# Projected pairwise products on eight cores: loads of A and W held back, pair 0 stored in three parts, fewer matmuls

## The chip, the cores and the metric

The kernel runs on all 8 cores of one Trainium2 chip. Each core takes 64 of the 512 batch rows and shares nothing with the others. The metric is the device time of one execution, in microseconds, of the slowest core. A traced run also gives the span of every core, from its first to its last instruction.

## The reference

Inputs are float32: A and B of shape (512, 32, 64) and W of shape (32, 64, 64). What is computed:

```
proj = jnp.einsum('bfe,fde->bfd', inputs_A, W)
p = proj[:, :, None, :] * inputs_B[:, None, :, :]
return p.reshape(B_, F_ * F_, E_)
```

So each of the 32 features of A is projected by its own 64x64 matrix, and every projected row is multiplied element by element with each of the 32 feature rows of B. The output has 1024 rows of 64 values for each batch row: per core 16.78 MB are written, and 1.57 MB are read.

## The kernel before, in words

The 32 features of A are taken as 16 pairs j. One product (a call of `multiply`) is one pair: it has two features h, and all of B. The 128 partitions are 64 batch rows twice; the lower half holds features 0 to 15 of B, the upper half features 16 to 31 (G = 16 each). A product reads the projection from PSUM (`ps_proj`, broadcast over B's features) and B from `head_sb`, and writes 128 x 2048 values, 1 MB, into `products_sb`. Every product has its own place there, so no buffer is used twice.

A projection is a 64x64 matmul on one quarter of TensorE (rows of a feature, columns of a half). Since both halves of the partitions need the same projection, each feature is multiplied twice with the same A and W, once into each half: four matmuls a pair (L85 to L101), 64 in all. A float32 matmul shows in the trace as two MATMUL rows and two LDWEIGHTS rows, hence 128 and 128.

Each engine has its own program, and only semaphores order them:

- SP issues four loads in a row, with no waits: `head` (A and W of pair 0 and four features of B), `b_rest` (the other twelve), `aw_near` (A and W of pairs 1 to 3) and `aw_far` (pairs 4 to 15). Then it waits for all stores.
- TensorE works in four groups (`GROUPS`): pair 0, pairs 1 to 3, 4 to 7, 8 to 15. It waits for `head`, `aw_near` and `aw_far` ahead of the first three, and signals `proj_ready` at each group's end.
- VectorE multiplies in the order of `PIECES`: pair 0 in two pieces (4 features of B, then 12, the second waiting for `b_rest`), then one product a pair. It waits for `proj_ready` where a group begins.
- ScalarE's queue stores each piece as soon as `products_ready` has counted it (L75 to L80): 256 KB, 768 KB, and fifteen times 1 MB.
- GpSimd does nothing but four small memsets at the start.

Loads travel on DMA queue q1 and stores on q10; both are served by the core's 16 DMA engines, each of which carries 8 of the 128 partitions of every transfer.

Of the kernel before, what the change touches and what calls it, by code (L numbers as in the profile page):

```python
# [1 line left out]

# [2 lines left out]

F32 = mybir.dt.float32
ALU = mybir.AluOpType

CORES = 8
P = 128  # L10
E = 64
PSUM_BANK = 512

G = 16
HEAD_G = 4
PAIRS = 16
ROWS = 64


PIECES = [(0, 0, HEAD_G), (0, HEAD_G, G)] + [(j, 0, G) for j in range(1, PAIRS)]


GROUPS = (range(0, 1), range(1, 4), range(4, 8), range(8, 16))


def piece_spans():

    spans, at = [], 0  # L30
    for _, g0, g1 in PIECES:
        spans.append((at, at + 2 * (g1 - g0) * E))
        at = spans[-1][1]
    return spans


def projected_pairwise_products(nc, head, b_rest, aw_near, aw_far, out):
    SPANS = piece_spans()
    NEAR = aw_near.shape[1]
    AW = ROWS + E  # L40

    with ExitStack() as ctx:  # L42
        def sb(name, shape):
            return ctx.enter_context(nc.sbuf_tensor(name, shape, F32))

        def sem(name):
            return ctx.enter_context(nc.semaphore(name))


        head_sb = sb("head_sb", [P, AW + G * E])  # L50
        aw_sb = sb("aw_sb", [P, PAIRS - 1, AW])
        products = sb("products_sb", [P, SPANS[-1][1]])

        ps_proj = ctx.enter_context(nc.psum_tensor("ps_proj", [P, len(GROUPS), 2, PSUM_BANK], F32))

        head_loaded = sem("head_loaded")
        b_rest_loaded = sem("b_rest_loaded")
        aw_near_loaded = sem("aw_near_loaded")
        aw_far_loaded = sem("aw_far_loaded")
        proj_ready = sem("proj_ready")  # L60
        products_ready = sem("products_ready")
        stored = sem("stored")

        block = ctx.enter_context(nc.Block())

        @block.sync
        def _(sp):
            in_head = AW + HEAD_G * E
            sp.dma_start(head_sb[:, 0:in_head], head[:, :]).then_inc(head_loaded, 16)  # L69
            sp.dma_start(head_sb[:, in_head:], b_rest[:, :]).then_inc(b_rest_loaded, 16)  # L70
            sp.dma_start(aw_sb[:, 0:NEAR, :], aw_near[:, :, :]).then_inc(aw_near_loaded, 16)
            sp.dma_start(aw_sb[:, NEAR:, :], aw_far[:, :, :]).then_inc(aw_far_loaded, 16)
            sp.wait_ge(stored, 16 * len(PIECES))

        @block.scalar  # L75
        def _(act):
            for n, (a, z) in enumerate(SPANS):
                act.wait_ge(products_ready, n + 1)
                place = out[a * P:z * P].rearrange("(p c) -> p c", p=P)
                act.dma_start(place, products[:, a:z]).then_inc(stored, 16)  # L80

        @block.tensor
        def _(pe):
            for q, pairs in enumerate(GROUPS):
                if q == 0:  # L85
                    pe.wait_ge(head_loaded, 16)
                elif q == 1:
                    pe.wait_ge(aw_near_loaded, 16)
                elif q == 2:
                    pe.wait_ge(aw_far_loaded, 16)  # L90
                for k, j in enumerate(pairs):
                    for h in range(2):
                        rows = slice(h * E, (h + 1) * E)
                        if j == 0:
                            a, w = head_sb[rows, 0:ROWS], head_sb[rows, ROWS:AW]
                        else:
                            a, w = aw_sb[rows, j - 1, 0:ROWS], aw_sb[rows, j - 1, ROWS:AW]
                        for half in range(P // ROWS):
                            last = nc.tensor.matmul(  # L99
                                ps_proj[half * ROWS:(half + 1) * ROWS, q, h, k * E:(k + 1) * E],  # L100
                                a, w, start=True, stop=True)  # L101
                last.then_inc(proj_ready, 1)

        @block.vector
        def _(dve):
            def multiply(n, q, k):
                _, g0, g1 = PIECES[n]
                a, z = SPANS[n]
                shape = [P, 2, g1 - g0, E]
                proj = ps_proj[:, q, :, k * E:(k + 1) * E].rearrange("p h (o e) -> p h o e", o=1)  # L110
                b = head_sb[:, AW + g0 * E:AW + g1 * E].rearrange("p (o g e) -> p o g e", o=1, e=E)
                nc.vector.tensor_tensor(  # L112
                    products[:, a:z].rearrange("p (h g e) -> p h g e", h=2, e=E),
                    proj.to_broadcast(shape), b.to_broadcast(shape),
                    ALU.mult).then_inc(products_ready, 1)

            n = 0
            for q, pairs in enumerate(GROUPS):
                dve.wait_ge(proj_ready, q + 1)
                for k, j in enumerate(pairs):  # L120
                    while n < len(PIECES) and PIECES[n][0] == j:
                        if n == 0:
                            dve.wait_ge(head_loaded, 16)
                        elif n == 1:
                            dve.wait_ge(b_rest_loaded, 16)
                        multiply(n, q, k)
                        n += 1


# [40 lines left out]
```

## Time and profile before

| | us |
|---|---|
| median of 2 runs (60.93 to 61.07) | 61.0 |
| the profiled execution's own time | 60.98 |
| its longest span (core 5) | 59.2 |
| spans of the other cores | 57.7 to 58.7 |
| VectorE busy on core 5 | 35.5 |
| TensorE busy on core 5 | 4.3 |

The profiled execution takes 60.98 us, 1.8 us more than its longest span; that is the part of the time outside the first and the last instruction. In the views by window a DMA share of 1.00 means that all 16 DMA engines are at work, so one engine alone is a share of 0.06.

### The profile page before, as it was taken

Reading aid. Unit: us, or ns where it says so; the run is one execution under the profiler, and the core shown is the slowest. Engines: PE = TensorE matmul, PEld = TensorE weight load, DVE = VectorE, ACT = ScalarE, POOL = GpSimd, SP = SyncE. Lnnn points to the kernel's source line nnn. Section 1 sums busy time; section 2 is a strip of 40 time slices with the busy share of each in tenths; the row PEclk is TensorE's granted clock in tenths of the full one; section 3 lists DMA queues with packets and bytes.
Section 4 is the critical chain, followed back from the end, with each engine's and each line's share of the span. In section 5 each row is a group of like instructions: output and inputs, shape, how many; then the busy total and the mean of one; then the engine's idle time right before and its main releaser. Section 6 shows DMA issues by size and latency. Waiting matters only on the chain.

```text
span 59.2 us, 323 instructions; the slowest of 8 cores (57.7 to 59.2 us)
## 1 busy us (share of the span) xinstructions
PE 4.3 (7%) x128; PEld 3.7 (6%) x128; DVE 35.5 (60%) x17; POOL 0.2 (0%) x4
## 2 busy tenths in 40 slices
PE   0030418910000000000000000000000000000000
PEld 0020408900000000000000000000000000000000
DVE  0006979999999999999999999995000000000000
POOL 1000000000000000000000000000000000000000
DMA  0789999799999999999999999999999999999100
GB/s 0 164 174 251 332 350 421 328 404 388 354 349 349 376 343 349 354 354 354 338 349 371 354 343 354 349 343 349 349 365 349 376 349 343 343 365 321 72 22 11
DMA packets 3025, 18.37 MB, mean 310 GB/s; under 512 B 336, under 2 KB 592, under 8 KB 1104
## 3 DMA queue, kind: packets, MB, share of 16 engines
q10 hardware_dynamic: 2448, 16.78, 79.6%
q1 hardware_dynamic: 576, 1.57, 9.8%
q8 instruction: 1, 0.02, 0.1%
HBM read 1.57 MB, written 16.78 MB: 310 GB/s over the span
## 4 chain that ended last, share of the span: by engine, by line
DVE 52%; DMA 9%; DVEq 4%; PE 2%; SPq 1%; issue 0%
DVE products_sb L112 52%; DMA aw_sb<-aw_near 9%; DVEq L42 4%; PE ps_proj L99 2%; SPq L70 1%; SPq L69 1%
## 5 line engine op out<-in xcount | busy, mean ns | idle before, releaser
L112 DVE TENSOR_TENSOR products_sb<-ps_proj,head_sb 128x2048 f32<-128x2048 f32 (+2 forms) x17 | 35.5, 2156 | 5.3 <-PE ps_proj L99 4.8
L99 PE MATMUL ps_proj<-aw_sb 64*64 64x64 f32 x120 | 3.8, 315 | 4.0 <-DMA aw_sb<-aw_near 2.5
L99 PEld LDWEIGHTS ps_proj<-aw_sb 64*64 64x64 f32 x120 | 3.4, 220 | 4.4 <-DMA aw_sb<-aw_near 2.7
L99 PE MATMUL ps_proj<-head_sb 64*64 64x64 f32 x8 | 0.5, 339 | 3.8 <-DMA head_sb<-head 3.8
L99 PEld LDWEIGHTS ps_proj<-head_sb 64*64 64x64 f32 x8 | 0.3, 203 | 3.8 <-DMA head_sb<-head 3.8
L140 POOL MEMSET const-bfloat16-1.0<- 128x1 bf16 x1 | 0.1, 101 | 0.0
L140 POOL MEMSET const-uint8-127<- 128x1 uint8 x1 | 0.1, 101 | 0.0
L140 POOL MEMSET const-float32-0.0<- 128x1 f32 x1 | 0.1, 98 | 0.2 <-issue 0.2
L140 POOL MEMSET const-float32-1.0<- 128x1 f32 x1 | 0.1, 98 | 0.0
## 6 DMA issues: line engine op xcount, KB each, us to landing
products<-products_sb ACTq DMA_DIRECT2D x15, 1024.0 KB, 12.2
aw_sb<-aw_far SPq DMA_DIRECT2D x1, 768.0 KB, 7.0
products<-products_sb ACTq DMA_DIRECT2D x1, 768.0 KB, 4.3
head_sb<-b_rest SPq DMA_DIRECT2D x1, 384.0 KB, 4.4
products<-products_sb ACTq DMA_DIRECT2D x1, 256.0 KB, 4.8
head_sb<-head SPq DMA_DIRECT2D x1, 192.0 KB, 3.0
aw_sb<-aw_near SPq DMA_DIRECT2D x1, 192.0 KB, 5.1
```

What stands on the lines that cost most here:

```text
L42: with ExitStack() as ctx:
L69: sp.dma_start(head_sb[:, 0:in_head], head[:, :]).then_inc(head_loaded, 16)
L70: sp.dma_start(head_sb[:, in_head:], b_rest[:, :]).then_inc(b_rest_loaded, 16)
L99: last = nc.tensor.matmul(ps_proj[half * ROWS:(half + 1) * ROWS, q, h, k * E:(k + 1) * E], a, w, start=True, stop=True)
L112: nc.vector.tensor_tensor(products[:, a:z].rearrange("p (h g e) -> p h g e", h=2, e=E), proj.to_broadcast(shape), b.to_broadcast(shape), A ...
L140: nc = bacc.Bacc("TRN2", target_bir_lowering=False, num_devices=CORES)
```

## The change

It does four things.

1. A and W of pairs 1 to 15 come in three loads in place of two: `near` (pairs 1 and 2), `mid` (3 to 7) and `far` (8 to 15). SP issues `mid` after the first product is done and `far` after the second; before, both stood in the queue from the start.
2. Pair 0 is multiplied and stored in three pieces in place of two: features 0 to 3, 4 to 9 and 10 to 15 of B.
3. GpSimd, once `mid` has landed, copies A of its five pairs twice side by side (`mid_twice`), and the same for the eight pairs of `far`. TensorE then projects a feature with one matmul of 128 columns of A in place of two of 64. This holds for 13 pairs; pairs 0 to 2 stay as they were.
4. The groups of projections are now pair 0, pairs 1 and 2, pairs 3 to 7 and pairs 8 to 15.

```diff
-PIECES = [(0, 0, HEAD_G), (0, HEAD_G, G)] + [(j, 0, G) for j in range(1, PAIRS)]
-GROUPS = (range(0, 1), range(1, 4), range(4, 8), range(8, 16))
+HEAD_G = 4
+PIECES = ([(0, 0, 2, 0, 4), (0, 0, 2, 4, 10), (0, 0, 2, 10, 16)]
+          + [(j, 0, 2, 0, G) for j in range(1, PAIRS)])
+HEAD, NEAR, MID, FAR = range(0, 1), range(1, 3), range(3, 8), range(8, 16)
+GROUPS = (HEAD, NEAR, MID, FAR)
+MID_AFTER, FAR_AFTER = 1, 2
...
-            sp.dma_start(aw_sb[:, 0:NEAR, :], aw_near[:, :, :]).then_inc(aw_near_loaded, 16)
-            sp.dma_start(aw_sb[:, NEAR:, :], aw_far[:, :, :]).then_inc(aw_far_loaded, 16)
+            sp.dma_start(near_sb[:, :, :], near[:, :, :]).then_inc(near_loaded, 16)
+            sp.wait_ge(products_ready, MID_AFTER)
+            sp.dma_start(mid_sb[:, :, :], mid[:, :, :]).then_inc(mid_loaded, 16)
+            sp.wait_ge(products_ready, FAR_AFTER)
+            sp.dma_start(far_sb[:, :, :], far[:, :, :]).then_inc(far_loaded, 16)
...
+        @block.gpsimd
+        def _(pool):
+            def double(twice, once, pairs):
+                a = once[:, :, 0:ROWS].rearrange("p j (o r) -> p j o r", o=1)
+                nc.gpsimd.tensor_copy(
+                    twice[:, :, :, :],
+                    a.to_broadcast([P, len(pairs), 2, ROWS])).then_inc(a_doubled, 1)
+
+            pool.wait_ge(mid_loaded, 16)
+            double(mid_twice, mid_sb, MID)
+            pool.wait_ge(far_loaded, 16)
+            double(far_twice, far_sb, FAR)
...
+            def both_halves(q, k, twice, aw):
+
+                for h in range(2):
+                    rows = slice(h * E, (h + 1) * E)
+                    last = nc.tensor.matmul(
+                        ps_proj[:, q, h, k * E:(k + 1) * E],
+                        twice[rows, k, :, :].rearrange("p o r -> p (o r)"), aw[rows, ROWS:AW],
+                        start=True, stop=True)
+                return last
...
+            pe.wait_ge(a_doubled, 1)
+            for k in range(len(MID)):
+                last = both_halves(2, k, mid_twice, mid_sb[:, k, :])
+            last.then_inc(proj_ready, 1)
+            pe.wait_ge(a_doubled, 2)
+            for k in range(len(FAR)):
+                last = both_halves(3, k, far_twice, far_sb[:, k, :])
+            last.then_inc(proj_ready, 1)
```

TensorE's whole program, before:

```order
L82 UNCONDITIONAL_BRANCH [waits barrier_Pool_Activation_PE_DVE_SP_release]
L99 MATMUL ps_proj<-head_sb 64x64 [waits head_loaded]
L99 MATMUL ps_proj<-head_sb 64x64 x3
L99 MATMUL ps_proj<-aw_sb 64x64 [waits aw_near_loaded]
L99 MATMUL ps_proj<-aw_sb 64x64 x11
L99 MATMUL ps_proj<-aw_sb 64x64 [waits aw_far_loaded]
L99 MATMUL ps_proj<-aw_sb 64x64 x47
L42 UNCONDITIONAL_BRANCH
```

and with the change:

```order
L107 UNCONDITIONAL_BRANCH [waits barrier_Pool_Activation_PE_DVE_SP_release]
L114 MATMUL ps_proj<-head_sb 64x64 [waits head_loaded]
L114 MATMUL ps_proj<-head_sb 64x64 x3
L114 MATMUL ps_proj<-near_sb 64x64 [waits near_loaded]
L114 MATMUL ps_proj<-near_sb 64x64 x7
L123 MATMUL ps_proj<-mid_sb,mid_twice 128x64 [waits a_doubled]
L123 MATMUL ps_proj<-mid_sb,mid_twice 128x64 x9
L123 MATMUL ps_proj<-far_sb,far_twice 128x64 [waits a_doubled]
L123 MATMUL ps_proj<-far_sb,far_twice 128x64 x15
L45 UNCONDITIONAL_BRANCH
```

The 64 matmuls become 4 + 8 + 10 + 16 = 38, and the two larger groups wait for GpSimd instead of a load.

SP's program, with the change (before, its four loads stand in a row with no wait between them):

```order
L76 UNCONDITIONAL_BRANCH [waits barrier_Pool_Activation_PE_DVE_SP_release]
L78 DMA head_sb<-head 128x384
L79 DMA head_sb<-b_rest 128x768
L80 DMA near_sb<-near 128x256
L82 DMA mid_sb<-mid 128x640 [waits products_ready]
L84 DMA far_sb<-far 128x1024 [waits products_ready]
L45 UNCONDITIONAL_BRANCH [waits stored]
```

The 1920 values a partition of A and W that were in two loads are now in three, and 1664 of them are issued only when a product is done.

## Rows read from the trace of the kernel before

**Rows 1.** The page: queues, with packets, MB, share of 16 engines' span.

```profile
q10 hardware_dynamic: 2448, 16.78, 79.6%
q1 hardware_dynamic: 576, 1.57, 9.8%
q8 instruction: 1, 0.02, 0.1%
```

**Rows 2.** VectorE's products by form, core 5: busy us, mean ns, idle before.

```profile
L112 DVE TENSOR_TENSOR products_sb<-ps_proj,head_sb 128x2048 f32<-128x2048 f32 x15 | 33.1, 2280 | 0.5 <-PE ps_proj L99 0.5
```

**Rows 3.** Windows of core 5: us, PE, PEld, DVE, POOL, PEclk, DMA share, GB/s.

```profile
1.00:2.00 1.00, 0.00 (x0) 0.00 (x0) 0.00 (x0) 0.00 (x0) 1.00 0.10 15
...
0.00:14.00 14.00, 4.25 (x128) 3.69 (x128) 8.69 (x5) 0.20 (x4) 1.00 0.82 275
...
10.00:11.00 1.00, 1.00 (x48) 1.00 (x46) 1.00 (x2) 0.00 (x0) 1.00 0.78 317
11.00:12.00 1.00, 1.00 (x40) 0.82 (x32) 1.00 (x1) 0.00 (x0) 1.00 0.93 391
...
45.00:50.00 5.00, 0.00 (x0) 0.00 (x0) 0.00 (x0) 0.00 (x0) 1.00 1.02 356
```

**Rows 4.** Windows of core 3 at the end, same columns.

```profile
54.00:55.00 1.00, 0.00 (x0) 0.00 (x0) 0.00 (x0) 0.00 (x0) 1.00 0.33 115
55.00:56.00 1.00, 0.00 (x0) 0.00 (x0) 0.00 (x0) 0.00 (x0) 1.00 0.06 25
56.00:57.00 1.00, 0.00 (x0) 0.00 (x0) 0.00 (x0) 0.00 (x0) 1.00 0.06 25
57.00:58.00 1.00, 0.00 (x0) 0.00 (x0) 0.00 (x0) 0.00 (x0) 1.00 0.00 0
```

**Rows 5.** Queue q8 on core 2, window 12 to 13, columns as Rows 1.

```profile
q8 instruction: 1, 0.02, 7.2%
```

**Rows 6.** Queue q8 on core 7, window 11.5 to 12.5.

```profile
q8 instruction: 1, 0.02, 13.1%
```

**Rows 7.** Windows of core 2, same columns as Rows 3.

```profile
10.00:11.00 1.00, 0.87 (x32) 0.88 (x36) 1.00 (x1) 0.00 (x0) 1.00 0.63 258
11.00:12.00 1.00, 1.00 (x49) 1.00 (x44) 1.00 (x2) 0.00 (x0) 1.00 0.12 43
...
0.00:14.00 14.00, 4.25 (x128) 3.69 (x128) 7.26 (x5) 0.20 (x4) 1.00 0.72 242
```

**Rows 8.** Timeline of core 5: start, us, engine and line.

```profile
0.73 0.37 SPq L69 DMA_DIRECT2D head_sb<-head  x1
...
4.34 0.69 DVE L112 TENSOR_TENSOR products_sb<-ps_proj,head_sb 128x512 f32<-128x512 f32 x1 [4.34 <-PE ps_proj L99]
5.54 1.76 DVE L112 TENSOR_TENSOR products_sb<-ps_proj,head_sb 128x1536 f32<-128x1536 f32 x1 [0.51 <-DMA head_sb<-b_rest]
6.77 0.92 PE L99 MATMUL ps_proj<-aw_sb 64*64 64x64 f32 x24 [2.50 <-DMA aw_sb<-aw_near]
```

**Rows 9.** DMA of core 5, window 1 to 5, then 5 to 7.5.

```profile
q1 hardware_dynamic: 326, 0.66, 71.8%
...
q1 hardware_dynamic: 204, 0.73, 98.8%
```

**Rows 10.** DMA of core 5, window 8.5 to 10: packets, MB, rate.

```profile
DMA packets 152, 0.63 MB, mean 423 GB/s; under 512 B 14, under 2 KB 14, under 8 KB 152
```

**Rows 11.** DMA issues on the page: count, KB each, median us to landing.

```profile
aw_sb<-aw_far SPq DMA_DIRECT2D x1, 768.0 KB, 7.0
...
head_sb<-b_rest SPq DMA_DIRECT2D x1, 384.0 KB, 4.4
...
head_sb<-head SPq DMA_DIRECT2D x1, 192.0 KB, 3.0
aw_sb<-aw_near SPq DMA_DIRECT2D x1, 192.0 KB, 5.1
```

**Rows 12.** Timeline of core 2, where VectorE waits for pair 1.

```profile
9.10 2.29 DVE L112 TENSOR_TENSOR products_sb<-ps_proj,head_sb 128x2048 f32<-128x2048 f32 x1 [2.85 <-PE ps_proj L99]
```

More of the change, by code:

```diff
@@ L11, with projected_pairwise_products @@
 E = 64
-PSUM_BANK = 512
 G = 16
-HEAD_G = 4
 PAIRS = 16
 ROWS = 64
-PIECES = [(0, 0, HEAD_G), (0, HEAD_G, G)] + [(j, 0, G) for j in range(1, PAIRS)]
-GROUPS = (range(0, 1), range(1, 4), range(4, 8), range(8, 16))
+AW = ROWS + E
+PSUM_BANK = 512
+HEAD_G = 4
[4 more added lines that the diff above has]
+MID_AFTER, FAR_AFTER = 1, 2
 def piece_spans():
     spans, at = [], 0
-    for _, g0, g1 in PIECES:
-        spans.append((at, at + 2 * (g1 - g0) * E))
+    for _, h0, h1, g0, g1 in PIECES:
+        spans.append((at, at + (h1 - h0) * (g1 - g0) * E))
         at = spans[-1][1]
     return spans
-def projected_pairwise_products(nc, head, b_rest, aw_near, aw_far, out):
+def projected_pairwise_products(nc, head, b_rest, near, mid, far, out):
     SPANS = piece_spans()
-    NEAR = aw_near.shape[1]
-    AW = ROWS + E
+    IN_HEAD = AW + HEAD_G * E
     with ExitStack() as ctx:
@@ L82, in _, with quadrants @@
         @block.tensor
         def _(pe):
[L84 to L102, printed above, removed]
+            def quadrants(q, k, aw):
+                for h in range(2):
+                    rows = slice(h * E, (h + 1) * E)
+                    for half in range(2):
+                        last = nc.tensor.matmul(
+                            ps_proj[half * ROWS:(half + 1) * ROWS, q, h, k * E:(k + 1) * E],
+                            aw[rows, 0:ROWS], aw[rows, ROWS:AW], start=True, stop=True)
+                return last
@@ new lines, in both_halves @@
+            def both_halves(q, k, twice, aw):
+                for h in range(2):
+                    rows = slice(h * E, (h + 1) * E)
+                    last = nc.tensor.matmul(
+                        ps_proj[:, q, h, k * E:(k + 1) * E],
+                        twice[rows, k, :, :].rearrange("p o r -> p (o r)"), aw[rows, ROWS:AW],
+                        start=True, stop=True)
+                return last
+            pe.wait_ge(head_loaded, 16)
+            quadrants(0, 0, head_sb[:, 0:AW]).then_inc(proj_ready, 1)
@@ new lines, in _ @@
+            pe.wait_ge(near_loaded, 16)
+            for k in range(len(NEAR)):
+                last = quadrants(1, k, near_sb[:, k, :])
+            last.then_inc(proj_ready, 1)
[6 more added lines that the diff above has]
+                last = both_halves(3, k, far_twice, far_sb[:, k, :])
@@ L104, in _, with multiply @@
+            last.then_inc(proj_ready, 1)
         @block.vector
         def _(dve):
-            def multiply(n, q, k):
-                _, g0, g1 = PIECES[n]
+            def multiply(n):
+                j, h0, h1, g0, g1 = PIECES[n]
+                q = [j in pairs for pairs in GROUPS].index(True)
+                k = j - GROUPS[q].start
                 a, z = SPANS[n]
-                shape = [P, 2, g1 - g0, E]
-                proj = ps_proj[:, q, :, k * E:(k + 1) * E].rearrange("p h (o e) -> p h o e", o=1)
+                shape = [P, h1 - h0, g1 - g0, E]
+                proj = ps_proj[:, q, h0:h1, k * E:(k + 1) * E].rearrange("p h (o e) -> p h o e", o=1)
@@ L111, in multiply @@
                 b = head_sb[:, AW + g0 * E:AW + g1 * E].rearrange("p (o g e) -> p o g e", o=1, e=E)
                 nc.vector.tensor_tensor(
-                    products[:, a:z].rearrange("p (h g e) -> p h g e", h=2, e=E),
+                    products[:, a:z].rearrange("p (h g e) -> p h g e", h=h1 - h0, e=E),
                     proj.to_broadcast(shape), b.to_broadcast(shape),
                     ALU.mult).then_inc(products_ready, 1)
[L117 to L127, printed above, removed]
+            dve.wait_ge(proj_ready, 1)
@@ new lines, in _ @@
+            for n, (j, h0, h1, g0, g1) in enumerate(PIECES):
+                if n == 0:
+                    dve.wait_ge(head_loaded, 16)
+                elif n == 1:
+                    dve.wait_ge(b_rest_loaded, 16)
+                if g0 == 0 and j == NEAR.start:
+                    dve.wait_ge(proj_ready, 2)
+                elif g0 == 0 and j == MID.start:
+                    dve.wait_ge(proj_ready, 3)
+                elif g0 == 0 and j == FAR.start:
+                    dve.wait_ge(proj_ready, 4)
+                multiply(n)
@@ L136, with dram_in @@
     batch, F, _ = A.shape
-    near = len(GROUPS[1])
     spans = piece_spans()
     nc = bacc.Bacc("TRN2", target_bir_lowering=False, num_devices=CORES)
-    head = nc.dram_tensor("head", (P, ROWS + E + HEAD_G * E), F32, kind="ExternalInput").ap()
-    b_rest = nc.dram_tensor("b_rest", (P, (G - HEAD_G) * E), F32, kind="ExternalInput").ap()
-    aw_near = nc.dram_tensor("aw_near", (P, near, ROWS + E), F32, kind="ExternalInput").ap()
-    aw_far = nc.dram_tensor("aw_far", (P, PAIRS - 1 - near, ROWS + E), F32, kind="ExternalInput").ap()
+    def dram_in(name, shape):
+        return nc.dram_tensor(name, shape, F32, kind="ExternalInput").ap()
+    head = dram_in("head", (P, AW + HEAD_G * E))
+    b_rest = dram_in("b_rest", (P, (G - HEAD_G) * E))
+    near = dram_in("near", (P, len(NEAR), AW))
+    mid = dram_in("mid", (P, len(MID), AW))
+    far = dram_in("far", (P, len(FAR), AW))
     out = nc.dram_tensor("products", (P * spans[-1][1],), F32, kind="ExternalOutput").ap()
-    projected_pairwise_products(nc, head, b_rest, aw_near, aw_far, out)
+    projected_pairwise_products(nc, head, b_rest, near, mid, far, out)
     W_cols = W.reshape(PAIRS, 2, E, E).transpose(1, 3, 0, 2).reshape(P, PAIRS, E)
@@ L165 @@
         flat = np.asarray(r["products"]).reshape(-1)
-        for (j, g0, g1), (a, z) in zip(PIECES, spans):
-            y[c, :, j, :, :, g0:g1] = (flat[a * P:z * P].reshape(2, ROWS, 2, g1 - g0, E)
-                                       .transpose(1, 2, 0, 3, 4))
+        for (j, h0, h1, g0, g1), (a, z) in zip(PIECES, spans):
+            y[c, :, j, h0:h1, :, g0:g1] = (flat[a * P:z * P].reshape(2, ROWS, h1 - h0, g1 - g0, E)
+                                           .transpose(1, 2, 0, 3, 4))
     return y.reshape(batch, F * F, E)
```

26 lines of the change are left out of this document (16 added, 10 removed).

## The prediction, made before the changed kernel ran

> **What bounds the kernel now.** I read the queues first. The stores take 79.6% of the 16 DMA engines' span and the loads 9.8% [rows 1]: together 0.894 x 59.2 = 52.9 us of a span of 59.2. VectorE is busy for 33.1 us in the fifteen large products [rows 2] and idle in the window from 45 to 50, while the DMA engines are full there, at 356 GB/s [rows 3]. A product comes every 2.2 us and its 1.05 MB take 1.05/0.356 = 2.95 us to leave. So the store stream is the bound. The end moves only by what delays that stream early, or by what one DMA engine has more to do than the others.
>
> Both are in the rows. **At the start** loads are slow: 0.66 MB by 5.0 us, and from 5 to 7.5 us only the load queue moves, though the first product was done at 4.34 + 0.69 = 5.03 [rows 8, 9]: the first store waits behind `aw_far`. Then the streams run dry once more between 10 and 12 us. On core 5 the DMA share is 0.78 and 0.93, a hole of 0.22 + 0.07 = 0.3 us [rows 3]; on core 2 it is 0.63 and 0.12, a hole of 1.25 us [rows 7], because `aw_near` came late there and VectorE idled 2.85 us [rows 12].
>
> **At the end** one DMA engine works alone. On core 3 the share is 0.33 from 54 to 55, then 0.06, one sixteenth, for two whole microseconds, and 0.00 after 57 [rows 4]. The three windows hold 0.45 x 16 = 7.2 engine-us; if the lone engine ran for 3.0 of them, the other fifteen ran for 0.28 us each on average and were all done by about 55. So one engine is some 2.1 us behind. What did it have more to do? The queue q8, of kind instruction, moved one packet of 0.02 MB [rows 1]. It took 7.2% of 16 engine-us, 1.15 us on one engine, on core 2 [rows 5], and 2.1 us on core 7 [rows 6]. There it falls between 11.5 and 13 us, about when TensorE comes to the end of its 128 + 128 rows.
>
> **The change, part by part.**
>
> Part 1, fewer TensorE instructions. 64 matmuls become 38, so 256 rows in the trace become 152. If the instruction packet is TensorE's, because its program is longer than what is loaded ahead, a program of 152 may not need it. SP, ScalarE, VectorE and GpSimd have a few tens of instructions each, and no core shows a second q8 packet, so TensorE is the only candidate that I see. What its going is worth: at least the packet, 1.15 us; at most the whole lag with the last windows' share, 3.0 - 0.28 = 2.7 us. I take 2.1, the lone stretch that the rows show directly. The bound engine then is any of the other fifteen.
>
> Part 2, the held loads. Loads ahead of the first store shrink from 1.57 to 0.72 MB (192 + 384 + 128 KB). At the early pace they are in by about 5.3 us. `head` was issued at 0.73 and the share of its first two microseconds is 0.10 [rows 3, 8], so a transfer starts about 1.1 us after its issue. The first store and `mid` are issued at about 5.1 and start at 6.2: the DMA engines rest for 0.9 us in which they used to load. From 6.2 on nothing blocks: stores and loads can move together at the 423 GB/s of [rows 10], say 400. By 14.0 us that is 0.72 + 7.8 x 0.40 = 3.84 MB. Core 5 had moved 14 x 0.275 = 3.85 MB by then [rows 3] and gains nothing; core 2 had moved 14 x 0.242 = 3.39 [rows 7] and gains 0.45/0.356 = 1.3 us. The time is the slowest core's: I take 0.3 us. Bounds: -0.9 (the rest is pure loss) and +1.3 (what core 2 gains).
>
> Part 3, pair 0 in three pieces. By the pieces of 512 and 1536 (0.69 and 1.76 us [rows 8]) an element a partition costs 1.04 ns and a start 0.16 us, so 768 cost 0.96 us. VectorE pays 0.16 us more in all, hidden, since it has ended before 45 us and the stores run to the end. The second store leaves at about 6.5 instead of 7.3, which is what keeps the stream of part 2 fed. One store more costs ScalarE's queue one issue, and the DMA engines only its completion writes. I count both as nothing; part 2 has the gain.
>
> Part 4, the path to pair 3. VectorE has products until 5.54 + 2 x 0.96 + 2 x 2.2 = 11.86 (on core 5). `mid`, 320 KB, is issued at 5.1; landings take 3.0 to 7.0 us, and `b_rest`, nearest in size, took 4.4 [rows 11]: 9.5. No row shows a copy on GpSimd. Below it is VectorE's pace, 640 x 1.04 ns + 0.16 = 0.8 us; above I allow five times that, 4.1. I take 1.5, nearer to the engine that moves the same elements. Then 10 matmuls are 20 rows, and 24 took 0.92 us [rows 8]: 0.9. Ready at 11.9, which is when it is wanted. Behind it stands a cover: everything issued by then is 4.0 MB from 6.2 us at 0.41 MB/us, done at 15.9. Pair 3's product must thus start by 15.9 - 1.1 - 2.2 = 12.6. The chain has 0.7 us to spare; later than that, each us is lost whole. `far` is issued at 6.5 and wanted at 11.86 + 5 x 2.2 = 22.9; with the slowest landing and the dearest copy (7.0 and 6.1 us) it is there in time. The Trainium skill (GPSIMD Engine Reference, Performance versus the Vector engine) puts the best loop at 1.8 cycles an element at 1.2 GHz, an estimate of 0.96 us for the copy; by it the chain would end at 11.4. No row here shows it.
>
> Sum against the profiled execution: 60.98 - 2.1 - 0.3 = 58.6 us. Its own time equals the median of the runs, 61.0.
>
> **The rule that speaks against part 1.** On core 2 the packet came in the window from 12 to 13. By 11.0 TensorE had run 8 + 24 + 32 = 64 MATMUL rows and as many as 68 weight loads, 132 instructions [rows 7]. If a fetch takes as long to start as a load, 1.1 us, it was asked for after no more than about 132, and the changed program has 152: it would still be asked for. The Trainium skill (Runtime: NRT & Kernel Launch, Instruction fetch mechanics) says that programs stream in blocks of 16 KiB, 256 instructions, and that crossing a block is mostly hidden; its list of terms says the runtime puts instructions of its own around the kernel. One packet of 0.02 MB agrees with the block. By that page the lag would be nothing to gain, 60.7 us; by the rows the block costs one engine at least 1.15 us, and nothing hides it at the end.
>
> **The rivals.**
>
> A, the forecast, 0.48: the packet is gone and its lag with it, 58.6 us (57.9 to 59.6: the bounds of part 1 and most of part 2).
>
> B, 0.40: the packet stays, because it is asked for before the 152nd instruction, or it goes and the lag was something else. Only part 2 is left: 60.98 - 0.3 = 60.7 us (59.8 to 61.3). For it: the count above, and that the lag, 2.1, is larger than a packet of 1.15. Against it: the block has just the size of the old program, and only one engine in sixteen lags.
>
> C, slower, 0.12: `mid`'s path through SP's wait, a load among stores, GpSimd and TensorE takes too long, and the store stream runs dry. It decides from 12.6 us on. With a landing of 7.0, the slowest row, and a copy of 4.1 it is ready at 17.1, that is 4.5 us late: 60.7 + 4.5 = 65.2 with the packet, 63.1 without. With one of the two at its bound it is 2 us late, 62.7 or 60.6. Against it: the landing of 7.0 is that of 768 KB behind three other loads, and `mid` is 320 KB with none ahead of it.
>
> **Numbers.** Predicted 58.6. The range is 58.0 to 61.2: it holds most of A and of B and leaves out the late path and A's lucky end. A's own range is 57.9 to 59.6. Two per cent, about what can be told from no change, is 59.8 and 62.2. Faster: A but for 0.01, and 0.04 of B, 0.51. Same: the rest of B and part of C, 0.40. Slower: 0.09.
>
> **What would show it.** Part 1: no q8 row in the queues, and no stretch at a share of 0.06 before the end; a q8 row with a lone engine is B, no q8 row with a lone engine makes my reading of the lag wrong. Part 2: q10 packets before 7.5 us, no hole between 10 and 12, a rest near 5.5. Part 4: VectorE without idle time before pairs 3 and 8; a wait for `proj_ready` beyond 12.6 us with a DMA share under 1 after it is C.

## The result, and the profile after

The changed kernel takes 61.4 us (median of 43 runs, 60.77 to 62.63) against 60.95 us before (42 runs, 60.32 to 61.67), a ratio of 1.0072 with an interval of 1.0053 to 1.0091. It is slower by 0.4 us, where 2.4 us less had been forecast. A few executions of each kernel are slower because the cores of one die are; the ratios leave them out, so they are not quite the quotients of the medians. The profiled execution took 61.34 us, and its longest span is 59.5 us, on cores 2 and 7; the other cores lie between 56.8 and 59.3.

The page of the changed kernel, first the busy time of the engines in total, then the rate in 40 slices of the span, then the queues:

```profile
PE 7.3 (12%) x76; PEld 6.5 (11%) x76; DVE 35.6 (60%) x18; POOL 2.0 (3%) x6
...
GB/s 0 184 195 125 283 113 136 358 435 439 396 358 352 358 336 358 341 352 363 352 336 358 336 352 347 347 374 341 352 347 352 352 352 341 352 347 347 374 171 17
...
q10 hardware_dynamic: 2592, 16.78, 79.3%
q1 hardware_dynamic: 720, 1.57, 10.9%
```

The q8 row of [rows 1] is gone: TensorE now has 76 + 76 rows (a row is one record of a matmul or of a weight load in the trace), and no instruction packet is moved. In exchange the bytes fall to 113 and 136 GB/s in the sixth and seventh slice, about 7.4 to 10.4 us.

The windows of core 7 (us, busy time of the engines, granted clock, DMA share, GB/s), early and at the end. A packet is counted whole in the window in which it starts, so a share can exceed 1:

```profile
0.00:14.00 14.00, 3.60 (x44) 3.03 (x44) 7.87 (x6) 0.98 (x6) 1.00 0.71 213
...
7.00:8.00 1.00, 0.00 (x0) 0.00 (x0) 1.00 (x2) 0.00 (x0) 1.00 0.80 308
8.00:9.00 1.00, 0.00 (x0) 0.00 (x0) 1.00 (x1) 0.00 (x0) 1.00 0.37 37
9.00:10.00 1.00, 0.00 (x0) 0.00 (x0) 1.00 (x2) 0.17 (x1) 1.00 0.67 85
10.00:11.00 1.00, 0.41 (x4) 0.41 (x6) 1.00 (x1) 0.54 (x1) 1.00 0.91 308
...
56.00:57.00 1.00, 0.00 (x0) 0.00 (x0) 0.00 (x0) 0.00 (x0) 1.00 0.82 344
57.00:58.00 1.00, 0.00 (x0) 0.00 (x0) 0.00 (x0) 0.00 (x0) 1.00 0.31 131
58.00:59.00 1.00, 0.00 (x0) 0.00 (x0) 0.00 (x0) 0.00 (x0) 1.00 0.06 25
```

The end has changed its kind. In [rows 4] one engine worked alone for two whole microseconds; here nearly all engines work to 57, many of them into the next window, and one is alone for at most the last one. What is late is the whole stream, and the first row says since when: 14 x 0.213 = 2.98 MB by 14.0 us, where core 5 had 3.85 MB before [rows 3]. The difference of 0.87 MB is 2.4 us at 0.356 MB/us. The slow stretch is 8 to 10 us, with 37 and 85 GB/s while VectorE is busy all the time. The hole of [rows 3] had 317 and 391.

The timeline of core 7 (start, duration, engine, line, operation, idle time before) shows the new path:

```profile
3.77 0.69 DVE L154 TENSOR_TENSOR products_sb<-ps_proj,head_sb 128x512 f32<-128x512 f32 x1 [3.77 <-PE ps_proj L114]
4.49 0.33 SPq L82 DMA_DIRECT2D mid_sb<-mid  x1
4.50 11.21 ACTq L92 DMA_DIRECT2D products<-products_sb  x6
5.76 6.21 DVE L154 TENSOR_TENSOR products_sb<-ps_proj,head_sb 128x768 f32<-128x768 f32 x4 [1.29 <-DMA head_sb<-b_rest]
...
6.74 0.33 SPq L84 DMA_DIRECT2D far_sb<-far  x1
9.83 0.72 POOL L98 COPY mid_twice<-mid_sb 128x640 f32<-128x640 f32 x1 [9.38 <-DMA mid_sb<-mid]
...
10.60 2.40 PE L123 MATMUL ps_proj<-mid_sb,mid_twice 64*128 64x64 f32 x20 [3.78 <-POOL mid_twice L98]
13.04 4.49 DVE L154 TENSOR_TENSOR products_sb<-ps_proj,head_sb 128x2048 f32<-128x2048 f32 x2 [1.07 <-PE ps_proj L123]
```

`mid` and the first store are issued together at 4.5 us. The second product needs `b_rest`, so it ends at about 6.7, and only then can the second store and `far` be issued. Between 4.5 and 6.7 us there are thus 256 KB of stores and 320 KB of `mid` in hand beside the tails of the first loads, and nothing else.

The landings on the page (KB each, us from issue to landing) answer to [rows 11]:

```profile
products<-products_sb ACTq DMA_DIRECT2D x2, 384.0 KB, 7.2
far_sb<-far SPq DMA_DIRECT2D x1, 512.0 KB, 7.2
head_sb<-b_rest SPq DMA_DIRECT2D x1, 384.0 KB, 4.6
mid_sb<-mid SPq DMA_DIRECT2D x1, 320.0 KB, 5.3
```

### The profile page after: what moved, and what is told of

Read it like the earlier page. It is cut to its first block, busy times and chain, and to the rows that moved or that the text cites. A ratio compares the mean times of both kernels' runs of the same rounds, so it can differ in the third digit from the quotient of the medians.

```text
span 59.5 us, 224 instructions; the slowest of 8 cores (56.8 to 59.5 us)
## 1 busy us (share of the span) xinstructions
PE 7.3 (12%) x76; PEld 6.5 (11%) x76; DVE 35.6 (60%) x18; POOL 2.0 (3%) x6
## 3 DMA queue, kind: packets, MB, share of 16 engines
q1 hardware_dynamic: 720, 1.57, 10.9%
HBM read 1.57 MB, written 16.78 MB: 308 GB/s over the span
## 4 chain that ended last, share of the span: by engine, by line
DVE 46%; DMA 13%; PE 5%; DVEq 4%; POOL 1%; issue 0%
DVE products_sb L154 46%; DMA mid_sb<-mid 9%; DMA head_sb<-head 4%; PE ps_proj L123 4%; DVEq L45 4%; POOL mid_twice L98 1%; PE ps_proj L114 1%
## 5 line engine op out<-in xcount | busy, mean ns | idle before, releaser
L123 PE MATMUL ps_proj<-far_sb,far_twice 64*128 64x64 f32 x32 | 3.7, 421 | 2.0 <-POOL far_twice L98 2.0
L123 PEld LDWEIGHTS ps_proj<-far_sb,far_twice 64*128 64x128 f32 x32 | 3.5, 328 | 2.2 <-POOL far_twice L98 2.2
L123 PE MATMUL ps_proj<-mid_sb,mid_twice 64*128 64x64 f32 x20 | 2.4, 423 | 3.8 <-POOL mid_twice L98 3.8
L123 PEld LDWEIGHTS ps_proj<-mid_sb,mid_twice 64*128 64x128 f32 x20 | 2.2, 325 | 4.0 <-POOL mid_twice L98 4.0
L98 POOL COPY far_twice<-far_sb 128x1024 f32<-128x1024 f32 x1 | 1.0, 1040 | 3.4 <-DMA far_sb<-far 3.4
L98 POOL COPY mid_twice<-mid_sb 128x640 f32<-128x640 f32 x1 | 0.7, 716 | 9.4 <-DMA mid_sb<-mid 9.4
L114 PE MATMUL ps_proj<-near_sb 64*64 64x64 f32 x16 | 0.7, 324 | 2.4 <-DMA near_sb<-near 2.4
L114 PEld LDWEIGHTS ps_proj<-near_sb 64*64 64x64 f32 x16 | 0.5, 212 | 2.6 <-DMA near_sb<-near 2.6
```

What stands on the lines that cost most here:

```text
L98: nc.gpsimd.tensor_copy(twice[:, :, :, :], a.to_broadcast([P, len(pairs), 2, ROWS])).then_inc(a_doubled, 1)
L114: last = nc.tensor.matmul(ps_proj[half * ROWS:(half + 1) * ROWS, q, h, k * E:(k + 1) * E], aw[rows, 0:ROWS], aw[rows, ROWS:AW], start=True ...
L123: last = nc.tensor.matmul(ps_proj[:, q, h, k * E:(k + 1) * E], twice[rows, k, :, :].rearrange("p o r -> p (o r)"), aw[rows, ROWS:AW], star ...
```

## The experiments

Each kernel is timed against the kernel before on the same chip; ratios to that are what I compare, since the kernel before took 60.84 us on one of these chips, 60.83 on another and 61.43 on the third. One hundredth of a ratio is 0.61 us. Between chips the ratios are less sure than their intervals say: e2 and e12 differ only by four matmuls, and their medians are 59.01 and 59.09, but their ratios 0.9726 and 0.9611 are 0.7 us apart, as the kernel before was slower on the chip of e12. e1 to e4 share one chip, e5 to e8 a second, e9 to e12 a third. Where two kernels ran on different chips I give the difference of the medians too.

| | edit | median us | ratio (interval) | q8 packet starts |
|---|---|---|---|---|
| changed kernel | | 61.4 | 1.0072 (1.0053 to 1.0091) | none |
| e1_no_hold | changed, holds removed | 59.21 | 0.9782 (0.9710 to 0.9854) | none |
| e2_fewer_only | before, 160 rows | 59.01 | 0.9726 (0.9674 to 0.9777) | none |
| e3_hold_only | changed, 256 rows | 61.88 | 1.0195 (1.0151 to 1.0240) | at 16 to 18 us |
| e4_pad | changed, 256 rows, doubled A | 61.97 | 1.0206 (1.0153 to 1.0258) | at 17 to 21 us |
| e5_far_double | before, 192 rows | 61.19 | 1.0058 (1.0018 to 1.0098) | at 11 to 14 us |
| e6_hold_far | only `far` held | 60.96 | 1.0017 (0.9980 to 1.0054) | none |
| e7_hold_mid | both behind product 1 | 60.58 | 0.9993 (0.9961 to 1.0025) | none |
| e8_pad_early | e2 and 24 unused matmuls | 59.78 | 0.9840 (0.9782 to 0.9899) | at 16 to 18 us |
| e9_pad_late | the same, later | 60.34 | 0.9772 (0.9691 to 0.9852) | at 31 to 34 us |
| e10_far_deep | only `far` held, behind product 6 | 60.76 | 0.9862 (0.9801 to 0.9924) | none |
| e11_act_loads | held loads in the store queue | 61.54 | 1.0007 (0.9971 to 1.0044) | none |
| e12_176_rows | e2 and 4 unused matmuls | 59.09 | 0.9611 (0.9542 to 0.9681) | none |

### The two parts taken apart

**e1_no_hold** is the changed kernel with SP's two waits taken out.

```diff
-            sp.wait_ge(products_ready, MID_AFTER)
             sp.dma_start(mid_sb[:, :, :], mid[:, :, :]).then_inc(mid_loaded, 16)
-            sp.wait_ge(products_ready, FAR_AFTER)
             sp.dma_start(far_sb[:, :, :], far[:, :, :]).then_inc(far_loaded, 16)
```

> The changed kernel without SP's two waits: near, mid and far are issued back to back, everything else as changed. Theory T: the change gains about 2.1 us by losing the instruction packet (q8) and its lone DMA engine, and gives about 2.5 us back by the held loads, which leave the DMA engines half idle between 5 and 12 us. Then this is 59.0 to 59.5 us, ratio 0.97 to 0.98 to the kernel before, no q8 row, DVE without a wait before pair 3. Rival R: the loss is the path of the doubling (GpSimd's copy and 128-column matmuls at 120 ns a row); then holding matters little and this stays at 61.0 to 61.5.

Its windows on core 7, same columns as above:

```profile
0.00:14.00 14.00, 6.71 (x76) 6.33 (x76) 8.73 (x6) 1.96 (x6) 1.00 0.85 279
...
8.00:9.00 1.00, 0.51 (x6) 0.51 (x6) 1.00 (x1) 0.44 (x1) 1.00 1.01 398
9.00:10.00 1.00, 1.00 (x12) 1.00 (x12) 1.00 (x2) 0.65 (x1) 1.00 1.07 427
...
54.00:55.00 1.00, 0.00 (x0) 0.00 (x0) 0.00 (x0) 0.00 (x0) 1.00 0.57 213
55.00:56.00 1.00, 0.00 (x0) 0.00 (x0) 0.00 (x0) 0.00 (x0) 1.00 0.16 66
```

From 8 to 10 us the same engines that moved 37 and 85 GB/s now move 398 and 427. By 14.0 us 3.91 MB have gone instead of 2.98. The two waits alone cost 0.029 of the ratio, 1.8 us, or 2.2 us between the medians.

**e2_fewer_only** is the other part alone: the kernel before, with pairs 4 to 15 projected from doubled A, 160 rows in place of 256.

```diff
+            pool.wait_ge(aw_far_loaded, 16)
+            for z0, z1 in DOUBLE:
+                a = aw_sb[:, z0 - 1:z1 - 1, 0:ROWS].rearrange("p j (o r) -> p j o r", o=1)
+                nc.gpsimd.tensor_copy(
+                    twice_sb[:, z0 - 4:z1 - 4, :, :],
+                    a.to_broadcast([P, z1 - z0, 2, ROWS])).then_inc(a_doubled, 1)
```

> The kernel before with one part alone: pairs 4 to 15 are projected from doubled A (two GpSimd copies after aw_far), 160 TensorE rows instead of 256; loads, pieces and groups as before. T: 58.8 to 59.2 us (0.965 to 0.972), no q8 row, no stretch at a share of 0.06 at the end. Rival R: no gain, 61.0 or more, because the copies and the slower matmuls delay pair 4, or because the lone engine at the end has another cause and stays.

It has no q8 packet, and the end of its slowest core, 5, reads:

```profile
54.00:55.00 1.00, 0.00 (x0) 0.00 (x0) 0.00 (x0) 0.00 (x0) 1.00 0.65 246
55.00:56.00 1.00, 0.00 (x0) 0.00 (x0) 0.00 (x0) 0.00 (x0) 1.00 0.14 57
56.00:57.00 1.00, 0.00 (x0) 0.00 (x0) 0.00 (x0) 0.00 (x0) 1.00 0.00 0
```

No engine is left alone after 56, where [rows 4] showed one for two microseconds. The gain is 0.027 of the ratio, 1.7 us (1.8 between the medians). e1 and e2 ran on the same chip and agree within their intervals, so three stores for pair 0 and the loads in other sizes make no difference that can be told.

**e3_hold_only** is the changed kernel with its matmuls as before: no doubling, GpSimd without work, 256 rows, the holds left in.

```diff
-            pe.wait_ge(a_doubled, 1)
+            pe.wait_ge(mid_loaded, 16)
...
-                last = both_halves(2, k, mid_twice, mid_sb[:, k, :])
+                last = quadrants(2, k, mid_sb[:, k, :])
```

> The changed kernel without the doubling: three loads, two held, three pieces of pair 0, but four 64-column matmuls a pair, 256 TensorE rows and nothing on GpSimd. T: the q8 row is back and with it 2.1 us at the end; the path to pair 3 is 2 us shorter, which gives back 1 us at most: 62.3 to 63.5 us. Rival R: as the loss is the doubling, this is 61.0 or a little less.

It is the slowest but one, 1.0195, though 0.4 us below the range that I had given it. Its q8 row is back, which the page shows as in [rows 1]. So the loss does not need the GpSimd copies or the wide matmuls. The packet costs less here than in the kernel before (below); that gain is less than what the hold costs.

**e4_pad** keeps everything of the change and adds 26 matmuls whose result is not used, so that TensorE has 256 rows again.

```diff
+            pe.wait_ge(products_ready, 3)
+            for _ in range(26):
+                nc.tensor.matmul(ps_proj[0:ROWS, 0, 0, PSUM_BANK - E:PSUM_BANK],
...
```

> The changed kernel with 26 more matmuls at the end of TensorE's program (their results are not used, they write a PSUM bank that is done with), so that it has 128 + 128 rows again. T: the q8 packet is back, one DMA engine is 2 us behind at the end (share 0.06), 63.0 to 63.6 us, ratio to before 1.035 to 1.043. Rival: the lag is not the packet; then no lone engine, 61.4 as the changed kernel.

The packet comes back and the ratio rises by 0.0134, 0.8 us (0.6 between the medians). More instructions on TensorE are enough to bring it. The price is less than half of what I had expected here.

### What the packet costs, and from which row on it comes

**e5_far_double** doubles A for pairs 8 to 15 only: 192 rows.

```diff
+DOUBLE = [(8, 16)]
```

> The kernel before with doubled A for pairs 8 to 15 alone (one GpSimd copy): 192 TensorE rows (96 + 96) in place of 256. If the instruction packet is asked for near the 256th instruction: no q8 row, 58.8 to 59.2 us as with 160 rows. If it is asked for nearer the 132nd to 192nd, as I read from core 2 of the kernel before: a q8 row, 60.0 to 60.8 us.

192 rows are too many. The packet is there, and with it the lone engine. The profiled execution took 61.96 us, more than any other of this kernel (60.73 to 61.40), so I take from it only the order of events and the pattern at the end, and the time from the ratio. Core 7 first, then the rows of core 5 up to 12 us and its queue q8 from 11 to 12:

```profile
q8 instruction: 1, 0.02, 0.1%
...
55.00:56.00 1.00, 0.00 (x0) 0.00 (x0) 0.00 (x0) 0.00 (x0) 1.00 0.06 25
56.00:57.00 1.00, 0.00 (x0) 0.00 (x0) 0.00 (x0) 0.00 (x0) 1.00 0.06 25
57.00:58.00 1.00, 0.00 (x0) 0.00 (x0) 0.00 (x0) 0.00 (x0) 1.00 0.06 25
```

```profile
0.00:12.00 12.00, 3.94 (x78) 3.40 (x78) 5.88 (x4) 1.24 (x5) 1.00 0.75 231
...
q8 instruction: 1, 0.02, 10.1%
```

A quarter of the rows has gone, and nothing is gained: 1.0058, above the 60.0 to 60.8 us that I had expected. This is the control for e2, which has 32 rows less and is 0.033, or 2.0 us, faster (2.2 between the medians). On core 5 the packet starts before 12 us, when 156 of the 192 rows have started.

**e12_176_rows** is e2 with four matmuls that compute nothing used.

> The kernel of e2 (160 rows, no q8) with 4 more matmuls at the end of TensorE's program: 176 rows. 192 rows had the packet. If it is asked for between the 160th and the 176th: a q8 row and 59.8 us; if later: none and 59.0.

No q8 row, 59.09 us. A program of 176 rows asks for nothing and one of 192 rows does. That is a length and not a moment: e5's packet came when 156 rows had started, fewer than e12 runs in all without one. So the program is fetched ahead of the rows that run, and a count of rows that have run does not say how long a program may be.

**e8_pad_early** and **e9_pad_late** are e2 with 24 unused matmuls, 256 rows, behind the fourth and behind the eleventh product.

```diff
+            pe.wait_ge(products_ready, 4)
+            for _ in range(24):
+                nc.tensor.matmul(ps_proj[0:ROWS, 0, 0, PSUM_BANK - E:PSUM_BANK],
...
```

> The kernel of e2 (59.0 us, 160 rows) with 24 more matmuls behind the last group (results unused), 128 + 128 rows as in the kernel before, run at about 15 to 20 us. If the packet costs what it showed in the kernel before: 60.8 us. If it costs only its own 1.1 us on one engine, as the two held kernels suggest (0.5 to 0.6 us in their times): 59.6 to 60.1.

> As e8 (59.8 us), but its 24 extra matmuls wait for the eleventh product, so they run at about 28 us. If a packet that comes while the store stream is at its steady rate costs its own length on one engine, wherever it falls: 59.6 to 59.9 us, a q8 row near 28 us or, if it is asked for within the first 176 rows, at the same place as the first extra matmuls. If the cost grows the earlier the packet comes: nearer to 59.0.

e8, its slowest core, 4: the unused matmuls in the timeline, q8 from 16 to 18 us, and the end:

```profile
16.18 5.38 PE L128 MATMUL ps_proj<-aw_sb 64*64 64x64 f32 x48
...
q8 instruction: 1, 0.02, 4.6%
...
54.00:55.00 1.00, 0.00 (x0) 0.00 (x0) 0.00 (x0) 0.00 (x0) 1.00 0.93 328
55.00:56.00 1.00, 0.00 (x0) 0.00 (x0) 0.00 (x0) 0.00 (x0) 1.00 0.20 74
56.00:57.00 1.00, 0.00 (x0) 0.00 (x0) 0.00 (x0) 0.00 (x0) 1.00 0.06 25
```

The packet takes 0.046 x 32 = 1.5 us of one engine in the two microseconds of that view, and the ratio is 0.0114 above e2: 0.7 us (0.8 between the medians). TensorE itself does not stop for it: its 48 rows run on from 16.2 to 21.6 us. e9 is 0.0161 above e12, its companion on the same chip: 1.0 us, with intervals nearly as wide as the difference, and its median of 60.34 lies above the 59.6 to 59.9 that I had expected. e4 gave 0.8. So the packet costs 0.7 to 1.0 us from 16 us on, and 1.7 to 2.0 us where it comes at about 12 us (e2 against the kernel before, e5 against e2). e5 and e8 ran on one chip and both have a packet: the early one is 1.3 us dearer. Why is open. On some cores the stream rests at that time, as in [rows 7], but that the rest makes the price was not tried.

### What in the hold costs

**e6_hold_far** issues `mid` up front and holds `far` alone. It takes away what rival C needs: `mid` is there long before pair 3.

```diff
-            sp.wait_ge(products_ready, MID_AFTER)
```

> The changed kernel with only far held (after the second product); mid is issued with the first loads. Theory H1: what the hold costs is the time in which no queue has anything (5.3 to 6 us, and 8 to 9.3 us); mid fills the first, the second stays: 60.0 to 60.6 us. Rival H2: the cost is all from far, issued in the same moment as the second store and served ahead of it: 61.0 to 61.5. Rival H3: only the path to pair 3 (mid late, VectorE waits) costs: 59.2.

Still 0.0235, 1.4 us, slower than e1 (1.8 between the medians). Windows of its slowest core, 2:

```profile
7.00:8.00 1.00, 0.29 (x12) 0.10 (x4) 1.00 (x2) 0.54 (x1) 1.00 0.46 74
8.00:9.00 1.00, 0.77 (x8) 0.78 (x8) 1.00 (x1) 0.17 (x1) 1.00 1.11 66
9.00:10.00 1.00, 1.00 (x14) 1.00 (x12) 1.00 (x2) 0.00 (x0) 1.00 0.67 88
```

TensorE runs the projections of pairs 3 to 7 from 8 us on and VectorE, busy throughout, waits for none of them, and yet 0.23 MB move in these three microseconds. From 8 to 9 the share is 1.11 and the rate 66: the engines are not idle, they are held by packets that bring little. The queues of core 2 from 8 to 10 say which:

```profile
q1 hardware_dynamic: 33, 0.14, 86.8%
q10 hardware_dynamic: 6, 0.02, 2.3%
```

33 packets of a load take 0.868 x 32 = 27.8 engine-us (one engine busy for one microsecond), 0.84 us each. The time of 60.96 lies between what I had given to the rest alone (60.0 to 60.6) and to `far` alone (61.0 to 61.5).

**e7_hold_mid** lets `far` follow `mid` at once behind the first product.

```diff
-            sp.wait_ge(products_ready, FAR_AFTER)
```

> The changed kernel with mid and far both issued after the first product, far without a wait of its own. H1: the rest at 5.3 to 6 us stays and the hole at 8 to 9.3 us is filled: 59.8 to 60.4. H2: far is no longer in the second store's way: 59.3 to 59.8. H3: mid is as late as in the changed kernel: 61.0 or more.

0.9993, 1.3 us slower than e1 and 0.5 us faster than the change; none of my three ranges holds 60.58. On its slowest core, 2, the hole is at 5 to 7 us (141 and 151 GB/s), and from 7 to 8 it runs at 389 GB/s: holding both loads by one product costs no more than holding `far` by two (e6, on the same chip), and by the medians 0.4 us less.

**e10_far_deep** holds `far` until the sixth product, far from the start and from any rest.

```diff
-MID_AFTER, FAR_AFTER = 1, 2
+MID_AFTER, FAR_AFTER = 1, 6
...
-            sp.wait_ge(products_ready, MID_AFTER)
```

> As e6 (far alone held, 61.0 us), but held until the sixth product, at about 13 us, when several stores are queued; pairs 8 to 15 need it by about 23 us. If what a hold costs is that it falls where the queues are empty and beside the second store: no hole, 58.9 to 59.3 us. If any load among stores costs: 60 or more.

The stream is full when the load comes, and core 7 shows what that does:

```profile
14.00:15.00 1.00, 0.00 (x0) 0.00 (x0) 1.00 (x2) 0.00 (x0) 1.00 1.11 426
...
16.00:17.00 1.00, 0.00 (x0) 0.00 (x0) 1.00 (x2) 0.00 (x0) 1.00 0.88 156
17.00:18.00 1.00, 0.00 (x0) 0.00 (x0) 1.00 (x1) 0.00 (x0) 1.00 0.90 180
18.00:19.00 1.00, 0.00 (x0) 0.00 (x0) 1.00 (x2) 0.00 (x0) 1.00 1.05 238
```

The engines stay busy at half the bytes. But much of the loss is older: `far` is issued at 14.7 us, and by 14.0 core 7 had moved 3.30 MB where e1's had 3.91. The dip costs 0.52 MB more against e1 from 14 to 20 us, of which 413 GB/s in place of 347 from 20 to 25 us bring 0.33 back. Against e12 on the same chip e10 is 0.025 slower, 1.5 us. Its nearer relative is e1, on another chip: 1.6 us between the medians, but only 0.5 by the ratios. VectorE waits 4.08 us for pair 8 here, while the DMA share stays at 1.01 (24 to 27 us): the backlog of stores covers that wait.

**e11_act_loads** puts the held loads into ScalarE's queue, each behind the store that it used to race.

```diff
+                if n + 1 == MID_AFTER:
+                    act.dma_start(mid_sb[:, :, :], mid[:, :, :]).then_inc(mid_loaded, 16)
+                elif n + 1 == FAR_AFTER:
+                    act.dma_start(far_sb[:, :, :], far[:, :, :]).then_inc(far_loaded, 16)
```

> The changed kernel (61.4 us) with mid and far issued on ScalarE's queue, each right behind the store of the product it waited for, instead of on SP in the same moment. Theory G: two DMAs issued in the same moment from two queues start one after the other, 1.8 and 3.3 us after their issue, and the load goes first; with the store first the stream starts earlier: 60.0 to 60.8 us. Rival: only the bytes and the rest matter, not their order: 61.2 to 61.6.

1.0007 against 1.0072, but a median of 61.54 against 61.4, with 61.43 and 60.95 for the kernel before: no gain can be told, and the early bytes are as few as ever (180 GB/s to 14.0 us on core 4, the slowest). That the load is issued beside the second store and not behind it is not the bulk of the loss.

## Why the prediction was wrong

**Part 1 held, by its mechanism and nearly by its size.** The packet was TensorE's, it goes when the program is short enough, and the lone stretch of two microseconds goes with it; at most one microsecond of it is left, on cores 2 and 7 of the changed kernel. It was priced at 2.1 us; e2 measured 1.7 to 1.8, e5 against e2 2.0. The rule that spoke against it failed in its last step: from 132 instructions run when the packet was asked for it concluded that a program of 152 would ask as well. In e5 the packet does start with 156 rows run at most, and still a program of 176 rows asks for nothing (e12): what counts is the length, and the fetch runs ahead. The Trainium skill (Runtime: NRT & Kernel Launch, Instruction fetch mechanics) says that crossing a block is mostly hidden. For TensorE itself the runs agree: its rows run on across the packet in e8. For the time they do not: the store stream is the bound, one of its sixteen engines ends late where a packet was, and that costs 0.7 to 2.0 us.

**Part 2 is the step that failed.** It put the held loads at 0.3 us of gain, between a loss of 0.9 and a gain of 1.3. They cost 1.8 us (e1 against the change; 2.2 by the medians), outside both bounds. The working said: "From 6.2 on nothing blocks: stores and loads can move together at the 423 GB/s", hence 3.84 MB by 14.0 us. The slowest cores had 2.98 and 2.79 MB (0.213 and 0.199 x 14). The rate of [rows 10] belongs to a stretch in which almost only stores were moving (3 of its 152 packets were of a load). The rest that it did foresee, 5.3 to 6.2 us, had a share of 0.60 on core 7; the one from 8.0 to 8.6, with a share of 0.04, it had not. And the signs that it named for part 2 (stores before 7.5 us, no hole from 10 to 12, a rest near 5.5) came true or nearly so on core 7, with shares of 0.91 and 0.96 from 10 to 12, without the gain. Two things stood in place of its 423 GB/s, and they can be counted by core, against e1. First come the DMA rows of core 2 from 0 to 14 us, with the changed kernel and then without the holds:

```profile
DMA packets 1172, 2.79 MB, mean 199 GB/s; under 512 B 128, under 2 KB 384, under 8 KB 1152
...
q1 hardware_dynamic: 720, 1.57, 53.1%
q10 hardware_dynamic: 452, 1.21, 21.7%
```

```profile
DMA packets 1327, 3.92 MB, mean 280 GB/s; under 512 B 144, under 2 KB 400, under 8 KB 1168
...
q10 hardware_dynamic: 607, 2.35, 42.1%
q1 hardware_dynamic: 720, 1.57, 41.0%
```

The loads are the same 720 packets and 1.57 MB, but they take 0.531 x 224 = 119 engine-us in place of 92: 27/16 = 1.7 us of all engines. And the share over the 14 us is 0.75 instead of 0.83, 1.1 us more of rest. Together 2.8 us, and the two spans differ by 59.5 - 56.8 = 2.7. On core 7 the split is another one: the load queue takes 46.4% where it took 42.6, 0.5 us, and the share is 0.71 against 0.85, 2.0 us of rest; together 2.5, with spans of 59.5 and 57.2. So on one slow core the dearer loads are the larger part, on the other the rest.

The rest has a cause that the rows of before already held. From 5 to 7.5 us the loads had the engines to themselves at 98.8% [rows 9], and I read this as loads in the way of stores. But only 256 KB of stores existed then: the second store could not be issued before about 6.7 us, because its product waits for `b_rest`. Taking 0.85 MB of loads out of that stretch emptied it and put them into one in which the stores had a use for every engine. At 0.356 MB/us 0.85 MB are 2.4 us, and the 0.52 MB of `far` 1.5 us. The change measured 1.8 to 2.2, e6 1.4 to 1.8 and e10 1.5 against e12 (0.5 to 1.6 against e1). That the price is the held bytes at the store rate is arithmetic that fits these three and was not tried by itself; e7 (0.85 MB, 1.3 us) falls well below it, perhaps because its loads still find some of the empty stretch. In the changed kernel core 4 points the same way: `b_rest` was there in time, the second store could be issued at 5.9 us instead of 6.7, and the span is the shortest, 56.8.

**Part 3 held.** e1 and e2 differ by 0.0056 of the ratio with intervals of ±0.005 and ±0.007, so the third piece has no cost that can be told.

**Part 4 had all four terms mis-sized, and the sum came out late.** For core 7: `mid` was issued at 4.49 and not 5.1, landed in 5.3 us and not 4.4, the copy took 0.72 us and not 1.5, and the 20 rows took 2.40 us and not 0.9. A row with 128 columns of A costs 2.40/20 = 0.12 us where the rows of `near` cost 0.70/16 = 0.04 in the same trace; I had priced it at that of a narrow one. The width may not be the reason: the unused matmuls of e8, with 64 columns but all in one quarter of TensorE, took 5.38/48 = 0.11 us a row, while those of `near` go from quarter to quarter. Pair 3 began at 13.04, 0.4 us beyond the point from which C was to decide, and VectorE waited 1.07 us. The 1.8 cycles an element that the prediction took from the Trainium skill (GPSIMD Engine Reference, Performance versus the Vector engine) had given an estimate of 0.96 us for the copy. The measured 0.72 is below it, and the copy of 1024, for which the same figure gives an estimate of 1.54 us, took 1.04.

**Rival B was nearer in number and did not happen.** Its 60.7 us stood for a packet that stays or a lag of another cause; the packet went, and its lag with it.

**Rival C named the right direction and not the cause.** The wait of VectorE for pair 3 is not what made the change slow. Core 2 has no such wait and the longest span of all, 59.5 us; core 4 waits 1.6 us and has the shortest, 56.8:

```profile
L154 DVE TENSOR_TENSOR products_sb<-ps_proj,head_sb 128x2048 f32<-128x2048 f32 (+2 forms) x18 | 35.6, 2043 | 5.3 <-PE ps_proj L114 4.0 <-DMA head_sb<-b_rest 1.2
...
L154 DVE TENSOR_TENSOR products_sb<-ps_proj,head_sb 128x2048 f32<-128x2048 f32 (+2 forms) x18 | 35.5, 2043 | 5.9 <-PE ps_proj L114 4.3 <-PE ps_proj L123 1.6
```

The first row is core 2, the second core 4; the last entry of the second is the wait. e6 says the same: without the wait the loss stays. The share was not under 1 after pair 3's start either, which the forecast asked for as a sign of C: core 7 stands at 1.02 from 15 to 20.

**The sum.** Losing the packet was worth -1.7 to -2.0 us and the hold cost +1.8 to +2.2. The two cancel, and the change looks like a small loss. e1, e2 and e12, which keep the first and leave out the second, beat both kernels by 2 to 5 hundredths. What stays open: why a load that starts among stores takes its engines so long (0.84 us a packet in e6), and why the packet costs about twice as much at 12 us as later.

## What to carry to other kernels

Before a load is moved back to let stores go first, count the bytes of stores that can be issued in the time it leaves: if they are fewer than the load's, the queue rests, and the load is paid for in full where it lands among the stores. When one of sixteen DMA engines finishes alone, look for a packet of another queue, an instruction fetch for instance, and shorten the program that asks for it. A change of two parts should be priced and run part by part, since here a gain of nearly 2 us was hidden by a loss of the same size.

## What the runs showed of the hardware

- A single instruction packet of 0.02 MB cost 1.7 to 2.0 us of 61 when it came at about 12 us, and 0.7 to 1.0 us when it came at 16 us or later. A TensorE program of 176 rows had none (e12), one of 192 rows had one (e5), and there it started on core 5 with at most 156 rows begun.
- A load among full stores halves the bytes moved while the engines stay busy: 156 to 238 GB/s at a share of 0.88 to 1.05, against 377 to 426 around it (e10, core 7); part of it comes back later, at 413 GB/s from 20 to 25 us.
- In the changed kernel the two stores of 384 KB took a median of 7.2 us to land, the first of them issued in the same moment as `far`; without the holds they took 4.6 us, also on core 7 (e1). On core 7 the share from 8.0 to 8.6 us was 0.04, with that store and `far` both issued at 6.7.
- A float32 matmul row with 128 columns of A took 0.12 us; with 64 columns it took 0.04 us where the rows went from quarter to quarter of TensorE (`near`) and 0.11 us where all were in one (e8). So here one wide matmul was no cheaper in time than two narrow ones; what it saved is instructions.
